# A memory layer, attention and experts on one core: errors spread by TensorE alone, and two small jobs of attention moved from VectorE to GpSimd

## What was changed

In the memory loop `diag` goes: TensorE multiplies ident by the column err_s of a sequence, read 128 times over as the stationary operand, so that column d of the product holds err_s of d in every partition. That takes eight products of 128 columns per group for two of 512. Five fill products on `steady` at the chunk's end go. VectorE makes the outputs of a chunk at the start of the next one, group by group ahead of the wait for the norm, and `scale` with two instructions, since ScalarE divides the squared norms by 30 squared in its copy. ScalarE makes that copy for group 0 behind one square of group 1, not three.

In attention VectorE loses two jobs. The sum of x and vg: ScalarE copies vg from PSUM to `vg_tok` in slot 3, POOL adds it to x as the first thing in its step, and VectorE's statistics wait for that (`x_done`). The router's rounding: POOL does it with twelve instructions behind the router's sum (`choose_experts`).

```diff
-                            pe.wait_ge(diag_done[g], c + 1)
+                            pe.wait_ge(errs_done[g], c + 1)
                             for k in range(2):
-                                mm = pe.matmul(ps_y[g][:, k, :], ones[:],
-                                               diag[:, g, k * HB:(k + 1) * HB, :].rearrange("p b d -> p (b d)"),
-                                               start=True, stop=True)
+                                for b in range(HB):
+                                    mm = pe.matmul(ps_y[g][:, k, b * D:(b + 1) * D],
+                                                   err_s[:, g, k * HB + b:k * HB + b + 1].broadcast_to([P, D]), ident[:],
+                                                   start=True, stop=True)
...
-                        keep_running(5)
...
-                    act.activation(norm2[:, g], ps_h[g][:, 0:GB], ACT.Copy).then_inc(norm_c[g], 1)
+                    act.activation(norm2[:, g], ps_h[g][:, 0:GB], ACT.Copy, scale=1.0 / MAX_NORM ** 2).then_inc(norm_c[g], 1)
...
-                                if g == 1 and b == 3:
+                                if g == 1 and b == 1:
                                     squared_norms(0, c)
...
+                            outputs(g, c - 1, c)
                             dve.wait_ge(norm_done[g], c)
-                            dve.tensor_scalar(norm_inv[:, g], norm[:, g], 1e-6, None, ALU.add).then_inc(ninv_a[g], 1)
...
-                            dve.tensor_scalar(scale[:, g], norm_inv[:, g], 30.0, 1.0, ALU.mult, ALU.min)\
...
+                            dve.tensor_scalar(norm_over[:, g], norm[:, g], 1e-6 / MAX_NORM, 1.0, ALU.add, ALU.max)\
...
+                            dve.reciprocal(scale[:, g], norm_over[:, g]).then_inc(scale_done[g], 1)
...
-                        dve.tensor_tensor(diag[:, g], ident[:].rearrange("p (a d) -> p a d", a=1).broadcast_to([P, GB, D]),
...
-                    outputs(0, c, c + 1)
-                    outputs(1, c, c + 1)
+                    if last:
...
+                    if s == slot_of("vg") and on(i, 2):
+                        act.wait_ge(misc_full, used(i, "vg"))
+                        wait(act, x_done, i + 2)
+                        act.activation(vg_tok[:], by_tile(ps_m[:]), ACT.Copy).then_inc(misc_free, 1)
...
+                pool.tensor_copy(route_i[:, 0, :], key).then_inc(route_step, 1)
+                after(1)
+                pool.tensor_copy(near, route_i[:, 0, :]).then_inc(route_step, 1)
+                after(2)
+                pool.tensor_tensor(over, near, key, ALU.subtract).then_inc(route_step, 1)
+                after(3)
+                pool.tensor_scalar(over, over, 0.0, 1.0, ALU.is_gt, ALU.mult).then_inc(route_step, 1)
...
+                pool.tensor_scalar(wrap, left, 0.0, float(E), ALU.is_lt, ALU.mult).then_inc(route_step, 1)
...
+                pool.tensor_scalar(hot[:, T:2 * T, :], apart[:], 0.0, 1.0, ALU.is_equal, ALU.mult).then_inc(hot_done, 1)
...
+                    pool.tensor_tensor(x_tok[:, tokens(i + 2), :], x_tok[:, tokens(i + 2), :], vg_tok[:], ALU.add)\
+                        .then_inc(x_done, 1)
...
+                    choose_experts(i - 1)
...
-            def route_at(i, u):
...
-                        dve.tensor_tensor(x_tok[:, tokens(i + 2), :], x_tok[:, tokens(i + 2), :], by_tile(ps_m[:]), ALU.add)\
...
+                        dve.wait_ge(x_done, i + 3)
```

More of the change, by code:

```diff
@@ L15 @@
 EPS = 1e-5
+MAX_NORM = 30.0
 N_HEAD = 16
@@ L397, in memory_program @@
             err_s = sb3("err_s", [P, G, GB])
-            diag = sb3("diag", [P, G, GB, D])
             mta = sb3("mta", [P, B, D])
@@ L403, in memory_program @@
             norm = sb3("norm", [P, G, GB])
-            norm_inv = sb3("norm_inv", [P, G, GB])
+            norm_over = sb3("norm_over", [P, G, GB])
             scale = sb3("scale", [P, G, GB])
@@ L414, in memory_program @@
                                   "v_mm", "v_done"))
[L415 to L418, removed]
+            err_done, errs_done, spread_mm, keep_done, mta_done, ssq_done = (
+                sems(n) for n in ("err_done", "errs_done", "spread_mm", "keep_done", "mta_done", "ssq_done"))
+            norm_mm, norm_c, norm_done, over_done, scale_done = (
+                sems(n) for n in ("norm_mm", "norm_c", "norm_done", "over_done", "scale_done"))
             block = c3.enter_context(nc.Block())
@@ L630, in body @@
                         update(1)
-                    outputs(0, c, c + 1)
-                    outputs(1, c, c + 1)
+                    if last:
+                        for g in range(G):
+                            outputs(g, c, c + 1)
                 steps(nc.vector, body)
@@ L743, in attention_program @@
         a_t = sb("a_t", [P, S])
+        vg_tok = sb("vg_tok", [P, T, D])
         r_in = sb("r_in", [P, T, D])
@@ L751, in attention_program @@
         row = sb("row", [P, T, row_w])
-        route = sb("route", [P, 3, T])
-        route_i = sb("route_i", [P, 3, T], I32)
+        route = sb("route", [P, 8, T])
+        route_i = sb("route_i", [P, 2, T], I32)
+        apart = sb("apart", [P, T, E])
         e_iota = sb("e_iota", [P, T, E])
@@ L778, in attention_program @@
         misc_free = sem("misc_free")
+        x_done = sem("x_done")
         stat_done = sem("stat_done")
@@ L1245, in find_places, with choose_experts, after @@
                 pool.tensor_copy(pos_i[:], spot[:]).then_inc(pos_done, 1)
+            def choose_experts(b):
+                key, near, over, whole, fours, left, wrap = (route[:, k, :] for k in range(1, 8))
+                n = 11 * b
+                def after(k):
+                    pool.wait_ge(route_step, n + k)
+                    passed()
+                pool.wait_ge(key_step, 9 * (b + 1))
+                passed()
+                pool.tensor_copy(route_i[:, 0, :], key).then_inc(route_step, 1)
[5 more added lines that the diff above has]
+                pool.tensor_scalar(over, over, 0.0, 1.0, ALU.is_gt, ALU.mult).then_inc(route_step, 1)
+                after(4)
+                pool.tensor_tensor(whole, near, over, ALU.subtract).then_inc(route_step, 1)
+                after(5)
+                pool.tensor_scalar(route_i[:, 1, :], whole, 1.0 / E, 0.0, ALU.mult, ALU.add).then_inc(route_step, 1)
+                after(6)
+                pool.tensor_scalar(fours, route_i[:, 1, :], float(E), 0.0, ALU.mult, ALU.add).then_inc(route_step, 1)
+                after(7)
+                pool.tensor_tensor(left, whole, fours, ALU.subtract).then_inc(route_step, 1)
+                after(8)
+                pool.tensor_scalar(wrap, left, 0.0, float(E), ALU.is_lt, ALU.mult).then_inc(route_step, 1)
+                after(9)
+                pool.tensor_tensor(left, left, wrap, ALU.add).then_inc(route_step, 1)
+                after(10)
+                pool.tensor_tensor(apart[:], left.rearrange("p (t a) -> p t a", a=1).broadcast_to([P, T, E]), e_iota[:],
+                                   ALU.subtract).then_inc(route_step, 1)
+                after(11)
+                pool.tensor_scalar(hot[:, T:2 * T, :], apart[:], 0.0, 1.0, ALU.is_equal, ALU.mult).then_inc(hot_done, 1)
             def send_rows(b, ts):
@@ L1255, in body @@
             def body(i, r):
+                if on(i, 2):
+                    pool.wait_ge(misc_free, used(i, "vg"))
+                    passed()
+                    pool.tensor_tensor(x_tok[:, tokens(i + 2), :], x_tok[:, tokens(i + 2), :], vg_tok[:], ALU.add)\
+                        .then_inc(x_done, 1)
                 if on(i, 0):
@@ L1348, in body @@
                             pool.wait_ge(key_step, n)
-                            wait(pool, keys_done, i - 1)
                         passed()
@@ L1503, in body @@
                     for n in (first, first + 1):
-                        if on(i, -1):
-                            route_at(i, 2 * s + n - first)
                         if 0 <= b < B:
```

31 lines of the change are left out of this document (2 added, 29 removed).

## The computation

```python
# layer 1: a memory M (128x128) per sequence, updated once per chunk of 64 tokens (8 chunks)
outputs  = einsum('bci,boi->bco', chunk, M)                 # chunk: layernorm(x)
k_mean   = (chunk / maximum(norm(chunk), 1e-5)).mean(axis=1)
err      = value_gen(outputs).mean(axis=1) - einsum('boi,bi->bo', M, k_mean)   # value_gen(y) = silu(y W1) W2 + y
M_new    = gate * (alpha * M + eta * err[:, :, None] * k_mean[:, None, :]) + (1 - gate) * M
M        = M_new * minimum(30 / (norm(M_new) + 1e-6), 1.0)
x        = x + value_gen(outs)
# layer 2: attention with 16 heads of 8, then one of 4 experts per token
z        = layernorm(x)
t        = layernorm(z + attention(z) @ Wo + bo) * g + b
expert   = remainder(floor(t @ router_w + router_b), 4)
x        = x + layernorm(t + relu(t @ W1[expert] + b1) @ W2[expert] + b2) * g2 + b2_ln
```

## Where the time went without the edit

| | |
|---|---|
| runs, median (lowest to highest) | 1165.92 us (1162.47 to 1166.06), 3 runs |
| the profiled execution, its span | 1163.58 us, 1161.8 us |
| busy over the span: PE, DVE, ACT, POOL | 89%, 83%, 69%, 53% |
| memory loop, 55.5 to 175 us: PE, DVE, ACT, POOL busy | 104.1, 90.4, 62.5, 36.4 of 119.5 us |
| attention at its steady pace, 235 to 942 us | 650.5, 663.0, 597.9, 376.9 of 707 us |
| last blocks of experts, 985 to 1162 us | 148.9, 112.7, 76.4, 125.1 of 177 us |
| the largest group: VectorE's 1024 maxima (L1515) | 641.6 us, 684 ns each |

### One profiled run, no edit

How to read it: one execution, slowest core, us unless ns; L and a number is a source line. 1 busy time by engine, 2 the same in 40 slices (tenths; PEclk the granted TensorE clock), 3 DMA queues, 4 the chain that set the end, 5 groups by cost and what they waited for, 6 DMA issues and landing times.

```text
span 1161.8 us, 21383 instructions
## 1 busy us (share of the span) xinstructions
PE 1031.6 (89%) x6169; PEld 378.5 (33%) x6169; DVE 964.9 (83%) x2242; ACT 797.0 (69%) x1716; POOL 611.2 (53%) x1047
## 2 busy tenths in 40 slices
PE   4988887999998989999999899898998888999991
PEld 3744553222222322322222222232232222544440
DVE  8777773999999999999999999999999971568773
ACT  1454551178888888788888888888878787454550
POOL 6623323121646647457474574654745435677765
PEclk9999998999999999999999999999999999999996
DMA  5100004325234142351432523414235005377530
GB/s 164 14 1 0 0 0 95 84 43 111 57 67 106 43 103 80 71 111 50 81 98 53 111 74 68 104 41 106 76 75 111 21 21 171 110 229 196 170 120 14
DMA packets 101877, 94.39 MB, mean 81 GB/s; under 512 B 23102, under 2 KB 93183, under 8 KB 101769
## 3 DMA queue, kind: packets, MB, share of 16 engines
q1 hardware_dynamic: 94968, 80.19, 29.5%
q0 software_dynamic: 5504, 12.73, 3.1%
q10 hardware_dynamic: 1296, 0.20, 0.1%
HBM read 50.83 MB, written 42.92 MB: 81 GB/s over the span
## 4 chain that ended last, share of the span: by engine, by line
PE 38%; DVE 28%; issue 8%; POOL 8%; ACT 2%; POOLq 0%; ACTq 0%; DVEq 0%
DVE a_mx L1515 23%; PE ps_o L1046 14%; PE ps_x L1024 10%; POOL out L1662 6%; PE ps_s L1031 5%; PE ps_m L989 3%; PE ps_s L963 1%; PE ps_m L1005 1%; ACT a_prob L1130 1%; DVE a_attn L1417 1%; DVE a_stats L1453 1%; DVE x_tok L1448 1%; PE ps_m L1002 1%; PE ps_m L983 1%; ACT a_a_t L1144 1%
## 5 line engine op out<-in xcount | busy, mean ns | idle before, releaser
L1515 DVE TENSOR_REDUCE a_mx<-ps_x 128x1 f32<-128x512 f32 x1024 | 641.6, 684 | 54.8 <-PE ps_x L1024 50.5
L1130 ACT ACTIVATE a_prob<-ps_s 128x512 f32<-128x512 f32 x1024 | 542.8, 603 | 78.0 <-PE ps_s L1031 73.3
L1024 PE MATMUL ps_x<-ks,a_qs 48*128 48x512 bf16 x1024 | 328.3, 383 | 44.6 <-DVE a_mx L1515 43.3
L1031 PE MATMUL ps_s<-a_qs,ks 50*128 50x512 bf16 x1024 | 325.9, 384 | 8.7 <-ACT a_prob L1130 8.6
L1046 PE MATMUL ps_o<-a_prob,vaug 128*32 128x512 f32 x2048 | 273.6, 606 | 0.0
L1024 PEld LDWEIGHTS ps_x<-ks,a_qs 48*128 48x128 bf16 x1024 | 73.2, 93 | 347.0 <-DVE a_mx L1515 299.4
L1225 POOL CAST a_mx_parts<-a_mx 128x32 bf16<-128x32 f32 x32 | 6.6, 206 | 213.4 <-PE ps_m L987 167.8
L1662 POOL DMA_INDIRECT out<-vaug,e_ids x76 | 83.7, 1102 | 22.0 <-issue 22.0
L1031 PEld LDWEIGHTS ps_s<-a_qs,ks 50*128 50x128 bf16 x1024 | 72.7, 93 | 42.5 <-ACT a_prob L1130 38.4
L1252 POOL DMA_INDIRECT rows<-a_row,a_pos_i x64 | 64.8, 1013 | 28.4 <-issue 15.2
L1046 PEld LDWEIGHTS ps_o<-a_prob,vaug 128*32 128x32 f32 x2048 | 40.3, 108 | 74.4 <-issue 50.0
(11 more groups left out here) (264 smaller groups left out, 1557.0 us busy)
## 6 DMA issues: line engine op xcount, KB each, us to landing
stacks<-a_parts SPq DMA_DIRECT2D x192, 128.0 KB, 2.4
a_qs<-stacks SPq DMA_DIRECT2D x64, 192.0 KB, 4.4
ks<-stacks SPq DMA_DIRECT2D x64, 192.0 KB, 4.8
x_tok<-rows SPq DMA_DIRECT2D x19, 520.0 KB
rows<-vg_t SPq DMA_DIRECT2D x7, 520.0 KB, 4.8
a_qk<-in_L_ffn_W SPq DMA_DIRECT2D x13, 256.0 KB
a_z<-in_L_ffn_W SPq DMA_DIRECT2D x7, 256.0 KB
a_z_t<-in_L_ffn_W SPq DMA_DIRECT2D x6, 256.0 KB
```

The costliest lines, as they stand in the source:

```text
L1024: pe.matmul(ps_x[:, bank(b, n), :], qs[b % 2][own, pair, qt * P:(qt + 1) * P], ks[b % 2][own, pair, :], start=True, stop=True).then_inc(mx ...
L1031: pe.matmul(ps_s[:, bank(i, n), :], ks[r][own, pair, kt * P:(kt + 1) * P], qs[r][own, pair, :], start=True, stop=True).then_inc(qk_mm, 1)
L1130: act.activation(prob[:, (s // 2) % RING, u % 4, :], ps_s[:, bank(i, u), :], ACT.Exp, scale=SCALE).then_inc(exp_done, EXP_STEP)
L1515: dve.tensor_reduce(mx[:, half, col:col + 1], ps_x[:, bank(b, n), :], AX.X, ALU.max)\
```

## On the chip

The kernel now needs 1.5% less time.

The changed kernel takes 1148.34 us (median of 4 runs, 1147.07 to 1148.46) where the kernel before takes 1165.74: ratio 0.9851, 95% interval 0.9837 to 0.9864, so 1.5% faster. The forecast was 1147.5. The profiled runs are 15.35 us apart (1148.23 and 1163.58). The total came out as forecast, but not its terms.

| stretch | before, us | after, us | difference | forecast |
|---|---|---|---|---|
| start to the last y of the memory loop | 170.37 | 153.14 | -17.23 | -13.7 |
| to the first statistics of attention | 6.12 | 8.30 | +2.18 | +2.2 |
| to the ranks of sequence 0 | 153.45 | 153.24 | -0.21 | } -7.1 |
| to the ranks of sequence 14 | 651.84 | 647.97 | -3.87 | } |
| to TensorE's last product | 156.41 | 160.20 | +3.79 | +1.6 |

The account below looks back on a forecast made before the run. Bound by a closed memory-loop ring, then attention's chain alternating between VectorE and TensorE, with POOL at the ends. From the profiled 1163.58 us, -13.7 - 7.1 + 2.2 + 1.6 = -17.0 gives 1146.6; forecast 1147.5 with run offset, range 1140 to 1157.

Parts of the forecast that it names:

- The memory loop: Loop before attention: six chunks each 2.05 us shorter and 1.4 at the last one, -13.7 us in all.
- the price of a product of the spread: Memory loop: 0.27 us per 128-column product with one repeated column as stationary; bounds 0.24 below and 0.97 above.
- The norms' part: Memory loop: earlier copy of group 0's norms and two scale instructions for three give 0.55 us a chunk.
- The wait of VectorE: Memory loop: VectorE waits for group 1's last quarter, there at 100.05, so 1.5 of the diags' 2.46 us are won.
- Attention: Attention steps: 13 gain 0.49 us each and two gain 0.37, -7.1 us in all; bounds 0 and -8.3.
- The sum of x: Attention step: VectorE's 0.69 us saved returns as a wait of 0.5 to 0.7 for POOL; 0.12 taken as gain.
- The router: Attention step: five instructions leaving VectorE gain 0.37 us; twelve on POOL take 4.6, leaving 1.9 of room before hot.
- the sum eats the router's gain too: Rival, attention: the sum arrives half a microsecond a step later, so attention gains 0; 1154.5 us, chance 0.16.
- The start: First attention step: statistics wait for POOL, busy with constants, and start at about 178.7; +2.2 us.
- The end: Last attention step: TensorE stalls 3.5 us, but only POOL's delay remains at the later wait for rows; +1.6 us.
- The clock: Rival: TensorE's clock falls behind new idle gaps at attention's first and last steps, costing 2 to 4 us; 1151, chance 0.10.
- The slow rivals: Repeated-column stationary loads slowly in the memory loop (1186 us, chance 0.07); POOL's comparisons cost like its power (1188, chance 0.04).

Follow-up runs that it names:

- double_spread: The changed kernel with each of the 16 spread products of a chunk issued twice: 1173.22 us in one run.
- fill_last_rk: The changed kernel with 14 unused products of a constant on TensorE before it waits for the last sequence's hot: ratio 0.986 to the kernel before.
- x_only_pool: The changed kernel with the router back on VectorE, the sum of x staying on POOL: ratio 0.9864 to the kernel before.
- mem_only: The changed kernel's memory loop, with attention and all behind it as in the kernel before: ratio 0.9858 to the kernel before.
- router_only_pool: The changed kernel with the sum of x and projected memory back on VectorE, the router staying on POOL: ratio 0.9807 to the kernel before.
- after_again: The changed kernel itself, run once more beside later experiments: ratio 0.9845 to the kernel before, 1149.55 us.
- attn_only: The changed kernel's attention behind the memory loop of the kernel before: ratio 0.9994 to the kernel before.
- last_router_dve: The changed kernel with only the last sequence's router back on VectorE: ratio 0.9836 to the kernel before, 1147.2 us.
- spread_old_norms: The changed kernel with the spread of errors on TensorE but the norms handled as in the kernel before: ratio 0.9865 to the kernel before.

## Looking back

### Why the prediction was right in the sum and wrong in three terms

- **The memory loop, right mechanism, wrong size: -17.2 for -13.7.** The step that failed is the price of a product of the spread. I took the row of the value projection, 0.27, which over only four products also holds the change from and to other instructions; in a row the spread products take 0.22 to 0.24, and 0.21 on the path in double_spread, a little below even the lower bound of 0.24. Over 16 products that is 0.5 to 1.0 a chunk, and the spread gave 1.97 for the 1.5 forecast. The norms' part held (0.56 for 0.55). The wait of VectorE that the forecast put before the update's last quarter didn't come. The last chunk gave 2.0 (17.23 less the 15.24 by which err_s of the seventh chunk comes sooner) for 1.4.
- **Attention, too much: -4.1 for -7.1.** The sum of x was the open term; POOL took 1.27, the upper row of the two, and behind that the 0.69 came back whole: 0.00 a step for 0.12. The router gave 0.32 for 0.37; its end on POOL was forecast for 469.9, where 465.21 and 4.56 make 469.8, which changes nothing. So a step won 0.28 where 0.49 was forecast: the step that failed is the 0.12 for the sum, and to a lesser part the 0.37. The rival "the sum eats the router's gain too" did not happen either; the statistics came late by 0.57, not by half a microsecond more.
- The Trainium skill ("GPSIMD Engine Reference", Engine selection) had it that a two-input operation is about twice as slow on GpSimd. The trace agrees, 1.27 for 0.68, and so does what the prediction drew from it, that nothing is won by moving the sum; I gave the rule too little weight.
- **The start, right**: +2.18 for +2.2 at the first statistics. It reaches the first ranks: from the last y to them the eight profiles with the sum on POOL take 163.2 us on average (161.5 to 164.4), the six with it on VectorE 160.8 (159.6 to 161.5), 2.3 less.
- **The end, 3.8 in this pair for 1.6.** The step that failed is that only POOL's delay remains there. That delay is 1.0 (fill_last_rk against before), somewhat less than forecast; the other 2.8 are TensorE's low clock behind the stall, which the sum put at nothing. Over all profiles the difference is 1.9, near the 1.6, but only because a low clock behind the later wait for rows lengthens most profiles with the router on VectorE as well.
- **The clock**, a rival at 0.10, held at the end: it fell behind the stall, and it cost the 2.8 us by which fill_last_rk is shorter there, within the 2 to 4 of its price. The Trainium skill ("TensorE: Matmul & The Clock Gate", Why this matters for your kernels) advises against idle gaps between bursts for this reason, and the granted 0.57 agrees. In the memory loop the granted clock is 1.00 after as before, so the five fill products that went were not missed, as forecast.
- **The slow rivals** fell: comparisons on POOL took 0.23 to 0.29, a product with the repeated column 0.21 to 0.24.

So the sum was right by luck: a gain taken 3.5 us too small stood against one taken 3.0 too large. The profiles came out 1.7 short of the -17.0, by the end that cost 2.2 more in this pair of them, the medians 0.4 beyond it. The table above and not the total is the test of the working.

What stays open is the sum of x in the totals. By the ratios and their intervals it costs 0.7 us, give or take 3.5, in x_only_pool against mem_only, and 5.1, give or take 2.4, in after against router_only_pool. Both take in the 2.3 of the start and the 0.04 a step; closer than that the totals don't tell.

### What to carry to other kernels

Where work is moved off a busy engine and its result is needed there at once, compare the way back with the instruction: here 0.69 saved returned as a wait of 0.57, and the job that paid was the one whose result had 1.6 us of room. Price a run of like instructions by the distance of their starts in a long run, not by the total of a short one. And when a total comes out as forecast, cut both traces at the same events before believing the terms.

### What the runs showed of the hardware

- An fp32 product of 128 columns whose stationary is one column repeated 128 times takes 0.21 to 0.24 us in a row (after, double_spread). Four with a different 128x128 stationary each took 0.27 up to the next instruction (before).
- A chain of small dependent POOL instructions goes at 0.40 us each (12 in 4.79), comparisons and casts among them.
- With TensorE stalled for 3.30 us the granted clock behind it was 0.57 (after); with 14 products of a constant in the stall it was 1.00 and the end 2.8 us shorter (fill_last_rk).
- Seven profiles with the same code from the first statistics to the first ranks (after, after_again, attn_only, last_router_dve, fill_last_rk, spread_old_norms, double_spread) take 153.24 to 156.06 us there. A difference of less than 3 us between two profiles there says nothing of an edit.
